# A two-layer graph and expert network: the second layer's end in another order, and a shorter way into both expert loops

## What was changed

In both layers the block counts of the experts are summed by a TensorE product with a triangle of ones instead of by a ladder of shifted additions on VectorE, and the one-hot of block 0 (always expert 0, first rank 1) is made before the table is read. In layer 1 the work of the three parts is in another order on every engine. The loop of GpSimd takes one group less; the last group is written out, and the second accumulator is added to `out` after its second block, and the last two blocks are scattered to `out` one after the other.

```diff
@@ GpSimd, block_loop
-                with pool.Fori(0, group_count(pool, m)) as i:
+                groups = group_count(pool, m)
...
+                whole = groups
+                if m.gated:
+                    pool.wait_ge(stage, S_WHOLE)
+                    whole = pool.value_load(m.whole_i, min_val=m.experts // u - 1, max_val=m.blocks // u)
+                with pool.Fori(0, whole) as i:
                     for b in range(u):
...
+                        step(i, b)
...
+                for b in range(u - 2):
+                    step(whole, b)
...
+                pool.sem_inc(m.pool_passed, 1)
+                for a, b in ((0, 640), (640, 1200), (1200, N)):
+                    pool.dma_start(out[a:b, :], xf0_d[a:b, :], accum_op=ALU.add, max_dma_last_dim=4 * D
+                                   ).then_inc(merged, 16)
+                pool.wait_ge(merged, 48)
+                for b in range(u - 2, u):
+                    pool.wait_ge(m.y_scaled, whole * u + (b + 1 + CREDIT))
+                    scatter(b % 2, out)
+                    pool.wait_ge(m.scattered[b % 2], groups * (8 * u) + 16)
@@ ScalarE, end of layer 1
             mean_free(XN, yr, 0, u_ready)
             mean_free(XN, X, 0, xn_ready)
+            turned_part(0)
             mean_free(XN, yr, 1, u_ready)
-            turned_part(0)
-            mean_free(XN, X, 1, xn_ready)
             gates(0)
             scores(0)
+            mean_free(XN, X, 1, xn_ready)
+            mean_free(XN, yr, 2, u_ready)
             turned_part(1)
             gates(1)
-            mean_free(XN, yr, 2, u_ready)
+            roots(*TB[2])
             scores(1)
-            mean_free(XN, X, 2, xn_ready)
+            centred()
+            for t in range(*TB[2]):
+                centre(XN, X, t, xn_ready)
             turned_part(2)
@@ VectorE, block_table
-                link(V.tensor_copy(m.cuma, m.nblk))
-                now, then = m.cuma, m.cumb
-                for i in range((m.experts - 1).bit_length()):
-                    V.tensor_copy(then[:, 0:1 << i], now[:, 0:1 << i])
-                    link(V.tensor_tensor(then[:, 1 << i:], now[:, 1 << i:], now[:, 0:m.experts - (1 << i)], ALU.add))
-                    now, then = then, now
-                link(V.tensor_copy(m.cum_i, now[0:1, :]))
...
+                dve.sem_inc(stage, 1)
+                if between:
+                    between()
+                p = take(dve, ("cum" + layer,))
+                now, blocks_of = m.cuma, p[:, e:2 * e]
+                link(V.tensor_copy(now, p[:, 0:e]))
...
-                V.tensor_copy(m.iota128, m.iota_s)
-                if between:
-                    between()
...
+                ready_to_loop(m)
+                one_hot(m, 0, 1 + CREDIT, None)
                 p = take(dve, ("table" + layer,))
@@ VectorE, end of layer 1
             mixed(*TB[1])
+            choose(0)
             finished(*TB[1])
-            choose(0)
+            weigh(0)
             mixed(*TB[2])
-            weigh(0)
             keep(0)
             finished(*TB[2])
...
             def last_part():
-                weigh(2)
                 keep(2)
...
+            weigh(2)
             block_table(m1, "1", CAP, last_part)
@@ TensorE, load_and_table
+                pe.wait_ge(stage, S_BLOCKS0 if m is m0 else S_BLOCKS1)
+                p = bank(("cum" + layer,))
+                blocks_of = m.cumb[0:e, 0:1].bitcast(BF16)[:, 0:1].to_broadcast([e, 128])
+                mm(p[:, 0:e], blocks_of, m.before16[0:e, 0:e], start=True, stop=False)
+                mm(p[:, 0:e], blocks_of, m.ident16[0:e, 0:e], start=False, stop=True)
+                mm(p[:, e:2 * e], blocks_of, m.ident16[0:e, 0:e], start=True, stop=True).then_inc(product_done, 1)
@@ TensorE, end of layer 1
-            for t0, t1 in TB[:2]:
-                for t in range(t0, t1):
-                    out_tile(t)
-                for t in range(t0, t1):
-                    gcn_tile(t)
+            tiles(out_tile, *TB[0])
+            tiles(gcn_tile, *TB[0])
+            tiles(out_tile, *TB[1])
+            turn_part(0)
             gate(0)
-            out_tile(NT - 2)
+            gcn_tile(TB[1][0])
             turn_scores(0)
-            out_tile(NT - 1)
+            tiles(gcn_tile, TB[1][0] + 1, TB[1][1])
+            tiles(out_tile, *TB[2])
+            ranks(m1, ("pos", 0), *TB[0], S_LAST)
+            tiles(gcn_tile, *TB[2])
+            turn_part(1)
             gate(1)
-            ranks(m1, ("pos", 0), *TB[0], S_LAST)
-            gcn_tile(NT - 2)
             turn_scores(1)
-            gcn_tile(NT - 1)
+            turn_part(2)
             gate(2)
+            ranks(m1, ("pos", 1), *TB[1], S_LAST + 1)
             turn_scores(2)
-            ranks(m1, ("pos", 1), *TB[1], S_LAST + 1)
+            ranks_of_earlier(m1, ("pos", 2), *TB[2])
             load_and_table(m1, "1", S_LAST + 2, lambda: ranks(m1, ("pos", 2), *TB[2], None))
```

More of the change, by code:

```diff
@@ L134, in __init__ @@
         self.pool_passed = sem(name + "_pool_passed")
+        self.whole, self.whole_i = bcols[0:1, 10:11], bcols[0:1, 11:12].bitcast(I32)
         self.ew_in = [sem(f"{name}_ew_in{i}") for i in range(WSETS)]
@@ L195, in sage_and_mix, with turns @@
             pr.add(("mix", t), "dve")
-    def turned(ln, t0, t1):
+    def turns(ln, t0, t1):
         for t in range(t0, t1):
@@ L201, in plan_products @@
     sage_and_mix(0, 6)
-    turned(1, *TA[0])
+    turns(1, *TA[0])
     pr.add(("route", 0), "dve")
@@ L205, in plan_products @@
     pr.add(("sage", NT - 1), "dve")
-    turned(1, *TA[1])
+    turns(1, *TA[1])
     pr.add(("mix", NT - 1), "dve")
     pr.add(("route", 1), "dve")
-    turned(1, *TA[2])
+    turns(1, *TA[2])
     pr.add(("route", 2), "dve")
-    for what in ("pos0", "load0", "table0"):
+    for what in ("pos0", "load0", "cum0", "table0"):
         pr.add((what,), "dve")
@@ L230, in plan_products, with turned, tiles @@
             pr.add(("joint", j - 2), "act")
-    def turned_and_gated(b):
+    def turned(b):
         for t in range(*TB[b]):
             pr.add(("turn", 3, t), "act")
-        pr.add(("gate", b), "act")
-    for t0, t1 in TB[:2]:
+    def tiles(name, t0, t1):
         for t in range(t0, t1):
-            pr.add(("out", t), "dve")
-        for t in range(t0, t1):
-            pr.add(("gcn", t), "dve")
-    turned_and_gated(0)
-    pr.add(("out", NT - 2), "dve")
+            pr.add((name, t), "dve")
+    tiles("out", *TB[0])
+    tiles("gcn", *TB[0])
+    tiles("out", *TB[1])
+    turned(0)
+    pr.add(("gate", 0), "act")
+    tiles("gcn", TB[1][0], TB[1][0] + 1)
     pr.add(("score", 0), "act")
-    pr.add(("out", NT - 1), "dve")
-    turned_and_gated(1)
+    tiles("gcn", TB[1][0] + 1, TB[1][1])
+    tiles("out", *TB[2])
     pr.add(("pos", 0), "dve")
-    pr.add(("gcn", NT - 2), "dve")
+    tiles("gcn", *TB[2])
+    turned(1)
+    pr.add(("gate", 1), "act")
     pr.add(("score", 1), "act")
-    pr.add(("gcn", NT - 1), "dve")
-    turned_and_gated(2)
+    turned(2)
+    pr.add(("gate", 2), "act")
+    pr.add(("pos", 1), "dve")
     pr.add(("score", 2), "act")
-    for key in (("pos", 1), ("load1",), ("pos", 2), ("table1",)):
+    for key in (("load1",), ("pos", 2), ("cum1",), ("table1",)):
         pr.add(key, "dve")
@@ L421, in gps_kernel @@
         stage = sem("stage")
-        S_Z, S_MASK0, S_TABLE0, S_LAST, S_TABLE1 = 1, 2, 5, 6, 9
+        S_Z, S_MASK0, S_BLOCKS0, S_TABLE0, S_LAST, S_BLOCKS1, S_TABLE1, S_WHOLE = 1, 2, 5, 6, 7, 10, 11, 12
         routerw = SM[:, 1280:1312].rearrange("p (k e) -> p k e", k=KD)
@@ L719, in block_loop @@
                 u = m.unroll
-                with pool.Fori(0, group_count(pool, m)) as i:
-                    for b in range(u):
[L722 to L736, removed]
@@ L737, in block_loop, with next_gather @@
-                groups = group_count(pool, m)
-                for j in range(2):
-                    pool.wait_ge(m.scattered[j], groups * (8 * u) + 16)
-                for j in range(m.deep):
-                    pool.wait_ge(m.gathered[j], groups * (16 * u // m.deep) + 16 * len(range(j, m.ahead, m.deep)))
+                groups = group_count(pool, m)
+                def next_gather(i, b):
+                    pool.wait_ge(m.index_ready, i * u + (b + m.ahead + 1 + CREDIT))
+                    pool.wait_ge(m.x_turned, i * u + (b + m.ahead + 1 - m.deep + CREDIT))
+                    gather(m, (b + m.ahead) % m.deep)
@@ new lines, in scatter, with step @@
+                def scatter(j, to):
+                    pool.sem_inc(m.pool_passed, 1)
+                    nc.gpsimd.indirect_dma_start(
+                        out=to, out_offset=bass.IndirectOffsetOnAxis(ap=m.idxs[j], axis=0), in_=ysb[j],
+                        in_offset=None, compute_op=ALU.add if m.gated else ALU.bypass
+                    ).then_inc(m.scattered[j], 16)
+                def step(i, b):
+                    j = b % 2
+                    next_gather(i, b)
```

(130 more changed lines are left out.)

## The program it belongs to

```python
xn = _layernorm(x)
x = x + gcn(xn, edges) + attention(xn)          # layer 1, ends in a norm times gamma plus beta
xf = _layernorm(x)
scores = sigmoid(xf @ gate_w.T)
s = (scores + gate_b).reshape(T, G, E // G)
group_scores = top_k(s, 2)[0].sum(-1)
top_groups = top_k(group_scores, 4)[1]
s = where(in_top_groups, s, -inf)
idx = top_k(s, 8)[1]
w = take_along_axis(scores, idx); w = w / w.sum(-1) * 2.5
y = sum over the 8 choices of w * (silu(xf @ w1[e]) * (xf @ w3[e])) @ w2[e]
x = x + y
```

## The kernel as it stood

| | us |
|---|---|
| median of 3 runs (lowest, highest) | 1618.2 (1617.52, 1621.22) |
| the profiled execution's own time | 1620.97 |
| its span in the trace | 1619.1 |
| TensorE busy in it | 1478.4 (91%) |
| VectorE busy in it | 930.4 (57%) |
| GpSimd busy in it | 469.4 (29%) |
| share of TensorE in the chain that ended last | 87% |

### Its profile

The page is one execution under the profiler, slowest core; times in us unless marked ns, Lnnn a source line. Parts: engine busy times, 40 slices in busy tenths (PEclk is TensorE's granted clock), DMA queues, the critical chain, the costliest instruction groups (busy, mean ns, idle before and its releaser), DMA issues.

```text
span 1619.1 us, 25621 instructions
## 1 busy us (share of the span) xinstructions
PE 1478.4 (91%) x6367; PEld 776.6 (48%) x6368; DVE 930.4 (57%) x2834; ACT 346.9 (21%) x697; POOL 469.4 (29%) x328
## 2 busy tenths in 40 slices
PE   5899999999996959999997399999999999999993
PEld 2345557654554634455443255555555555555551
DVE  7684542314345654549777666666666666666662
ACT  5421221200111223121023022222222222222220
POOL 0000000000002530006122345555455555555552
PEclk9999999999996989999998599999999999999997
DMA  8000010300124652210431067987978999988876
GB/s 258 1 1 1 1 53 1 116 1 16 32 80 156 219 157 75 76 38 11 137 96 58 27 150 185 255 236 191 259 164 240 309 281 261 307 244 204 205 198 107
DMA packets 142165, 218.83 MB, mean 135 GB/s; under 512 B 12100, under 2 KB 82587, under 8 KB 141756
## 3 DMA queue, kind: packets, MB, share of 16 engines
q1 hardware_dynamic: 113676, 148.68, 28.4%
q0 software_dynamic: 28432, 69.42, 20.0%
HBM read 178.41 MB, written 45.83 MB: 138 GB/s over the span
## 4 chain that ended last, share of the span: by engine, by line
PE 87%; DVE 6%; issue 2%; ACT 2%; DMA 1%; DVEq 1%; SPq 0%; POOL 0%; POOLq 0%; ACTq 0%
PE ps L1926 25%; PE ps L1832 15%; PE ps L1942 13%; PE ps L1759 8%; PE ps L1910 4%; PE ps L2062 3%; PE ps L2014 2%; PE ps L2016 2%; PE ps L1934 2%; PE ps L2155 2%; PE ps L1901 2%; PE ps L1804 1%; PE ps L1790 1%; PE ps L2079 1%; PE ps L1993 1%
## 5 line engine op out<-in xcount | busy, mean ns | idle before, releaser
L1926 PE MATMUL ps<-AT,T 128*128 x872 | 395.0, 596 | 1.0 <-ACT T L834 0.9
L1926 PEld LDWEIGHTS ps<-AT,T 128*128 128x128 f32 x872 | 158.1, 191 | 159.6 <-issue 159.6
L1942 PE MATMUL ps<-AT,T 128*128 x432 | 203.3, 593 | 0.0
L1146 DVE TENSOR_TENSOR T<-W 125x1280 bf16<-125x1280 bf16 x113 | 168.7, 1493 | 0.0
L733 POOL DMA_INDIRECT out<-T,W x54 | 86.9, 1609 | 144.9 <-DVE T L1183 134.9
L733 POOL DMA_INDIRECT layer_norm_rows<-T,W x54 | 85.7, 1586 | 131.5 <-DVE T L1183 124.3
L840 ACT ACTIVATE T<-ps 128x256 f32<-128x256 f32 x109 | 41.9, 384 | 335.2 <-PE ps L1926 335.2
L1832 PE MATMUL ps<-W,T 128*125 128x512 f32 x240 | 109.3, 610 | 2.8 <-DVE T L1596 2.3
L703 POOL DMA_INDIRECT T<-layer_norm_rows,W x56 | 97.8, 1746 | 41.4 <-DVE W L1166 25.2
L1832 PE MATMUL ps<-W,XNT 128*125 128x512 f32 x240 | 104.8, 592 | 0.0
L745 POOL CAST H<-cols 125x80 bf16<-125x80 f32 x1 | 0.3, 315 | 353.3 <-PE ps L1759 353.3
(11 more groups left out here) (373 smaller groups left out, 2147.5 us busy)
## 6 DMA issues: line engine op xcount, KB each, us to landing
AT<-in_w SPq DMA_DIRECT2D x192, 512.0 KB, 6.3
layer_norm_rows<-XN SPq DMA_DIRECT2D x20, 224.0 KB
W<-in_w1e SPq DMA_DIRECT2D x8, 512.0 KB, 4.5
W<-in_w2e SPq DMA_DIRECT2D x8, 512.0 KB, 5.7
X<-in_x SPq DMA_DIRECT2D x10, 250.0 KB
layer_norm_rows<-in_zeros_d SPq DMA_DIRECT2D x9, 256.0 KB, 4.7
T<-in_x SPq DMA_DIRECT2D x10, 224.0 KB
XN<-expert_rows SPq DMA_DIRECT2D x10, 224.0 KB
```

The source lines that it names most:

```text
L1146: V.tensor_tensor(m.hot[j], m.iota128.rearrange("p (a s) -> p a s", a=1).to_broadcast([NP, NT, SB]), m.shifted[j].rearrange("p (t a) -> p ...
L1926: last = mm(p, xt_[j][:, k * 128:(k + 1) * 128], weights(e, k * m.width, m.width), start=(m.gated and k == 0), stop=(k == KD - 1))
L1942: last = mm(psum[B_Y[j]][:, :], htb[j][:, c * 128:(c + 1) * 128], weights(e, KD * m.width + c * D, D), start=(c == 0), stop=(c == 1))
```

## Expected

TensorE's paced loops, most of the time, were taken as unchanged; only three stretches outside them change. Gains of 2 + 3.5 + 1.5 + 1 = 8 us off 1618.2 us led to a forecast of 1610.5 us, range 1606 to 1616.

## On the chip

Change in run time: -0.95%.

The changed kernel took 1604.27 us in the median of 4 runs (1603.22 to 1605.35), the kernel before 1617.87 us beside it (1617.52 to 1621.22): 13.6 us less. The ratio of the two is 0.9905, with a 95% interval of 0.9893 to 0.9917. The profiled execution took 1604.47 us, with a span of 1602.2 us.

The account below looks back on a forecast made before the run.

Parts of the forecast that it names:

- the new order of layer 1's end: Reordered work of the three parts at layer 1's end: a gain of 1 us, give or take 3.
- about the same idle time only moves: VectorE's wait for layer 1's first scores: 6.14 us idle before, about as much in another place despite scores some 14 us earlier.
- The moment at which the scores would come: Layer 1's first scores: some 14 us earlier, near 844 us, while mixed(1) ends near 838.
- The feared half clock in the second gate's product: Layer 1's second gate: half clock and the serial chain delay every choice some 6 us; with longer scatter waits, 1622 us.
- The end: Behind the last blocks: the merge starts 12.2 us earlier, two scatters then stand in line; a gain of about 2 us.
- two scatters in line: Last two blocks' scatters behind the merge: each takes about 5.2 us with its issue, giving back most of 12.2 us.
- a term that the forecast left constant: The merge behind the landing ahead of it: 20.5 us to the span's end before; moved earlier, it ends near 1606.9.
- The tables: Block-count tables of both layers: product for ladder, register load dropped, first one-hot earlier; gains of 3.5 and 1.5 us.
- Layer 1's: Layer 1's table: 2.35 us ladder replaced by a hidden product, register load dropped, one-hot overlapped; a gain of 3.5 us.
- layer 0's: Layer 0's table: half the ladder, nothing to hide the product under; register load and overlap gain about 1.5 us.

## Afterwards

### Why the prediction was too small

**The main cause.** The forecast of 8 us missed above all the new order of layer 1's end, which it took for 1 us. In the traces this stage went from 111.1 to 104.8 us, 6.3 us; with the old order alone put back into the changed kernel it took 109.85 us, 5.0 us more than in the changed kernel. The forecast had allowed at most 4 us for it. (The whole time of that kernel, 1611.47 us, was measured in another set of runs; beside the kernel before it is 0.9951, where the changed kernel is 0.9905.) The other 1.3 us do not need the order: the kernel before waited 1.5 us for the second part's ranks, which TensorE made at 1.2 GHz, and in the run with the old order its clock had risen in time and the wait was 0.2 us.

**The step that failed: "about the same idle time only moves".** The forecast held that earlier scores gain little, since VectorE waits for them as long in another place. As a reading of the wait it was right: VectorE idles 6.7 us for the first scores, against 6.1 us before. The moment at which the scores would come was right too: 844 us forecast, 840.45 us measured, in a trace that runs some 4 us ahead of the one before. But I priced the moved work as if it took as long in its new place. Before, VectorE finished tiles 4 to 7 while TensorE was still making their graph products, one every 3.4 us, and while GpSimd multiplied the same tiles by gamma: 14.4 us. Now it waits for the scores and chooses first, the products and the multiplication run ahead in that time, and the finishing takes 10.2 us. The first weighing now stands ahead of GpSimd's multiplication of tiles 8 and 9 instead of beside it and went from 3.8 to 1.8 us. These two are 6.2 us; a slower finishing of tiles 8 and 9, 9.0 instead of 7.5 us, and small shifts take 1.4 us back, and that is the 4.8 us by which the second choice comes sooner.

Two runs show that it takes both. With the new order, but GpSimd's multiplication held until the first choice, nearly all was lost again. The stage took 109.9 us instead of 104.8 us: 2.3 us of the loss were in the finishing, and 2.5 us came behind it, with the second gate's product at the lower clock. With the old order and no multiplication on tiles 4 to 9, only the weighing's 2.0 us were won, and the finishing still took 14.4 us at TensorE's pace.

**TensorE's clock.** The feared half clock in the second gate's product did not come: TensorE idled 1.70 us ahead of it, the clock stayed at 1.00, and the product took 3.54 us. It was near. With the late multiplication TensorE idled 4.04 us there, the granted clock fell to 0.50, the product took 6.03 us, and VectorE waited 3.08 us for a root that ScalarE computes behind that gate. The mechanism was named rightly as a risk; the case that happened is the other one, because the finishing ahead of it had become shorter.

**The end: mis-sized.** The merge of the second accumulator moved ahead of the last two scatters. Forecast 2 us, measured 3.4 us (with the late merge put back, loop and end took 705.0 us, and 701.6 us in the mean of four kernels with the early one). The forecast took two scatters in line for 10.4 us; from the merge's landing to their own they took 11.3 us, against 12.2 us for the two steps of the loop that they replace. What pays more is a term that the forecast left constant: from the landing ahead of it to its own, the merge took 19.2 us in the kernel before and 19.4 us with the late merge put back, and takes 16.9 us now; its first DMA starts 0.6 us behind the landing, and not 3.0 us. Why it starts sooner stays open.

**The tables: about right.** The ladder of additions gave way to a product, and the first one-hot moved ahead of the table. Layer 1's was forecast at 3.5 us and measured 2.9 us, layer 0's at 1.5 us and measured 1.9 us, in kernels that differ in this alone. About 1.2 us of the latter is lost in layer 0's loop and the part behind it, which the forecast did not consider: 290.4 and 290.8 us with the old tables, 291.7 to 292.1 us with the new ones. What loses it stays open.

The sum of the terms as measured is 6.3 + 2.9 + 1.9 - 1.4 + 3.5 = 13.2 us between the two traces (the 1.4 us are the stage with layer 0's loop), against 13.6 us between the medians. The traces differ by another 3.7 us ahead of all this, where the two kernels are the same.

### What to carry to other kernels

Work that is moved to another place has another length there, since its length depends on who works beside it and who is ahead of it: price it by the pace of its producers and by the collisions in the new place, not by its old row. Where an engine must wait in any case, put that wait ahead of the work that other engines are still feeding: the producers run ahead meanwhile, and the work is short when it comes. And before taking one brake off a stretch, look for the second: here, in the old order, the collision alone, removed, gave nothing in the finishing (14.4 us with it and without it).

### What the runs showed of the hardware

- VectorE's addition of two 125x512 operands from on-chip memory took 0.68 us alone and 1.74 us while GpSimd multiplied tiles of the same size; with GpSimd's work left out in the same place it took 0.69 us. The Trainium skill, "SBUF — State Buffer", section "Who interferes with whom", says that a VectorE instruction with two inputs there contends with a GpSimd instruction that reads it. The trace agrees (0.68 against 1.74 us).
- Beside the same multiplication a scaling of 125x4 elements took 1.19 us instead of 0.17 us.
- TensorE's granted clock fell from 1.00 to 0.50 (1.2 GHz) in a stretch in which it idled for 4.04 us, and stayed at 1.00 where it idled 1.70 us; the eight matrix instructions of 500 columns behind them took 6.03 and 3.54 us. In the changed kernel it also idled for 2.84 us ahead of the last part, and from 878 to 882 us the clock was 0.50.
- The first of GpSimd's adding DMAs started 3.0 us behind the landing that it waited for when it followed the loop's end, and 0.6 us behind it when it followed the written-out blocks. The reading of the block count behind the loop is not it; the cause is open.
